# A transformer layer on eight cores: feed-forward tile 0 prepared inside the last attention units, SBUF laid out anew

### Which function is being tuned?

```python
# x: (16, 2048, 1024) f32, so 4096 rows per core
qkv = x @ qkv_w + qkv_b                        # 16 heads of 64
local  = softmax over the last 128 keys (banded, block 256)
pooled = x.reshape(B, 64, 32, D).mean(2)       # 64 latent tokens
remote = latent_attention(x @ rq_w, pooled @ rkv_w) @ rout_w
gate   = sigmoid(local @ gl_w + remote_h @ gr_w)
mixed  = gate * local + (1 - gate) * remote_h
x = layernorm(x + mixed @ out_w + out_b)
# feed-forward: activations rounded to 8 bits by row, weights to -1, 0, 1
g = silu(act_quant(x) @ wq(w_gate).T)          # 1024 -> 4096
u = act_quant(x) @ wq(w_up).T
x = layernorm(x + act_quant(g * u) @ wq(w_down).T)   # 4096 -> 1024
```

### Which lines change?

- The SBUF buffers are placed anew: ys, the ring of weights, the two halves of xqT, yscr, xqTM, qt, mx and pm, which tile 0 needs, lie over attention buffers whose last reader is early (wq, wk, wrq, xb, xhT, bo, bv among them), and inner lies from the weight staging buffer (slab) on.
- Rows of tile 0 are loaded at step 114 and their statistics, normalisation, quantisation and transposes are done between steps 116 and 128, one block of 128 rows every three steps. The first four ring slots (1 MB each) are loaded at step 120.
- Chunks 0 to 8 of tile 0's gate and up products, with their silu, inner and running maximum, are issued in steps 128 to 133 (v = 16); two output projections of unit 14 move one step back, and unit 15's four mixes all go to step 132.
- The down weights are quantised in tile 0's chunks 11 to 31 (21 of them) and tile 1's chunks 0 to 10 (11 of them), where all 32 lay in tile 0. PSUM banks follow an explicit list of uses.

```diff
+
+
+FILL_END = [[("at", 0, -1)],
+            [("lpv", 0, -1), ("o", 2, -2), ("o", 3, -2)],
+            [("r", 0, -1), ("r", 1, -1), ("r", 2, -1), ("r", 3, -1)],
+            [("lt", 1, -1)],
+            [("g", 0, -1), ("g", 1, -1), ("g", 2, -1), ("g", 3, -1)],
+            [],
+            [],
+            [("o", 0, -1), ("o", 1, -1)]]
+ROW_S = 8 * (NU - 2) + 4
+EARLY = {0: (0,), 2: (1, 2), 3: (3,), 4: (4, 5, 6, 7), 5: (8,)}
+N_EARLY = 9
+DOWN_C = 11
+
+
+def row_at(s, lag):
+
+    n = s - ROW_S - lag
+    return (n // 3,) if n % 3 == 0 and 0 <= n // 3 < QG else ()
+
+
+def fill_order():
+
+    out = []
+    for v in range(-2, NU + 2):
+        for j, step in enumerate(FILL_END if v == NU else FILL):
+            out += [(kind, part, v + du) for kind, part, du in step if 0 <= v + du < NU]
+            out += [("yt", t, 0) for t in row_at(8 * v + j, 3)]
+    return out
+
+
+FILLS = fill_order()
+FILL_AT = {f: n for n, f in enumerate(FILLS)}
 
 LEAVES = {"x": ("a_x", 2), "q": ("a_q", 4), "k": ("v_k", 4), "v": ("v_v", 4), "rq": ("v_rq", 1),
           "rkv": ("v_rkv", 1), "ls": ("v_lsub", 1), "at": ("a_at", 1), "lpv": ("a_lpv", 1),
...
+
+def down_chunk(i, c):
+
+    if i == 0 and c >= DOWN_C:
+        return (NGU + c - DOWN_C,)
+    if i == 1 and c < DOWN_C:
+        return (NGU + 32 - DOWN_C + c,)
+    return ()
 
...
     base = (nc.sbuf_base + 63) // 64 * 64
-    base = place(base, [("ident", 128, BF16), ("identf32", 128, F32), ("ones32", 128, F32),
-                        ("mcols", 8, F32), ("cols", 4, F32)])
+    base = place(base, [
+        ("ident", 128, BF16), ("identf32", 128, F32), ("ones32", 128, F32), ("mcols", 8, F32),
+        ("cols", 4, F32), ("scale2", 8, F32), ("cst", 8, F32), ("bst", 24, F32), ("ymv", 2, F32),
+        ("yq", 4, F32), ("yrs", 1, F32), ("omv", 8, F32), ("ors", 4, F32)])
     place(base, [
-        ("wq", 8192, BF16), ("wk", 8192, BF16), ("wv", 8192, BF16), ("wo", 8192, BF16),
-        ("wrq", 2048, BF16), ("wrk", 2048, BF16), ("wrv", 2048, BF16), ("wrout", 2048, BF16),
-        ("wgl", 128, BF16), ("wgr", 128, BF16), ("xb", 2048, BF16), ("xhT", 4096, BF16),
...
+                if s == ROW_S - 2:
+                    e.wait_ge(sm["t_q"], 4 * NU)
+                    for t in range(QG):
+                        s_y1(e, 0, t)
+                if s == 8 * (NU - 1):
+                    e.wait_ge(sm["t_v"], 4 * NU)
+                    for m in range(NR):
+                        s_ring(e, m)
+                if s == 8 * NU + 2:
+                    for t in range(QG):
+                        s_y1(e, 1, t)
         assert n == NCH + NGU
...
                 e.wait_ge(sm["t_dn"], 64 * i + 16 * (sg + 1))
         kind, i, sg = RINGSEQ[n]
+        if kind == "gu" and i == 0:
+            for r in range(4):
+                e.wait_ge(sm["tw%d" % r], 2 * (sg + 1) * 16)
         if kind == "dn" and i == 0 and sg == 0:
             for r in range(4):
...
     def sync_ffn(e):
-        e.wait_ge(sm["t_v"], 4 * NU)
-        for r in range(4):
-            e.wait_ge(sm["tw%d" % r], NGU // 4 * 16)
         for g in range(2):
             e.wait_ge(sm["y1_st%d" % g], NU * 16)
-        for n in range(NR):
-            s_ring(e, n)
-        for t in range(QG):
-            s_y1(e, 0, t)
         n = NR
-        for t in range(QG):
-            s_y1(e, 1, t)
         for i in range(NTILE):
...
-                    if last:
+                    if last and v != NU:
                         t_o(e, v - 2, 2)
                         t_o(e, v - 2, 3)
...
+                    if v == NU:
+                        t_o(e, v - 2, 2)
+                        t_o(e, v - 2, 3)
...
+                for t in row_at(s, 3):
+                    t_yT(e, 0, t)
+                if v == NU:
+                    for c in EARLY.get(j, ()):
+                        t_gu(e, 0, c, 0)
 
...
+    def t_gu(e, i, c, n):
+
+        bs = bank_s(i)
+        if c == 0:
+            e.wait_ge(sm["a_yt"], QG * i + QG)
+        if i == 0 and c == 0:
+            e.wait_ge(sm["a_exp"], NS)
+        if i == 0 and c == 1:
+            e.wait_ge(sm["a_pt"], NS)
+            e.wait_ge(sm["v_nrm"], NS)
+        if c % 4 == 0:
+            t_ring(e, n + c // 4)
+        seg = ring_slot(n + c // 4)
+        for h in range(2):
+            if c >= 2:
+                e.wait_ge(sm["a_silu" if h == 0 else "v_in"], 32 * i + c - 1)
+            elif i >= 2:
+                e.wait_ge(sm["v_e0"], QG * (i - 2) + QG)
+            og = 2 * c + h
+            for k in range(8):
+                mm = e.matmul(pf(bs + og % 4),
+                              seg[:, ((og % 8) * 8 + k) * 128:((og % 8) * 8 + k + 1) * 128],
+                              xqT(i)[:, k * 512:(k + 1) * 512], start=(k == 0), stop=(k == 7))
+            mm.then_inc(sm["t_gu"], 1)
+
     def t_gate_up(e, i, n):
...
+        for c in range(N_EARLY if i == 0 else 0, 32):
+            t_gu(e, i, c, n)
...
                         v_k(e, v + 1, 1)
-                if j == 4:
+                if j == 4 and v == NU:
+                    for i in range(4):
+                        v_gu(e, 0, 4 + i)
+                        v_mix(e, v - 1, i)
...
                     v_p1(e, 2 * s)
+                for t in row_at(s, 0):
+                    v_y_stats(e, 0, t)
+                for t in row_at(s, 1):
+                    v_y_norm(e, 0, t)
+                    v_y_max(e, 0, t)
+                for t in row_at(s, 2):
+                    v_y_quant(e, 0, t)
+                if v == NU and j != 4:
+                    for c in EARLY.get(j, ()):
+                        v_gu(e, 0, c)
...
+            e.wait_ge(sm["v_qm"], 32 * (i - 1) + c + 1)
+        if n == 0:
+            e.wait_ge(sm["a_p2"], NGU)
+        if n == 8:
+            for r in range(4):
+                e.wait_ge(sm["tw%d" % r], NGU // 4 * 16)
...
     def vector_ffn(e):
-        for t in range(QG):
-            v_rows(e, 0, t)
...
                     a_tape(e, k)
+                for t in row_at(s, 2):
+                    a_y1n_store(e, 0, t)
+                for t in row_at(s, 3):
+                    a_yT(e, 0, t)
+                if s == NS - 1:
+                    table(e, SILU_ID)
+                if v == NU:
+                    for c in EARLY.get(j, ()):
+                        a_gu(e, 0, c)
 
...
+    def a_gu(e, i, c):
+        n = 32 * i + c
+        for k in down_chunk(i, c):
+            if k == NGU:
+                e.wait_ge(sm["t_o"], 4 * NU)
+                for m in range(4):
+                    a_down_load(e, k + m)
+            else:
+                a_down_p2(e, k - 1)
+        e.wait_ge(sm["t_gu"], 2 * n + 1)
+        if n >= 2:
+            e.wait_ge(sm["v_in"], n - 1)
+        e.activation(A("sg")[:, (c % 2) * 512:(c % 2 + 1) * 512], pf(bank_s(i) + (2 * c) % 4),
...
 
     def g_rstd(e, out, var):
```

More of the change, by code:

```diff
@@ L57 @@
         [("o", 0, -1), ("o", 1, -1), ("lt", 0, 0)]]
-FLAT = [f for fs in FILL for f in fs]
-NF = len(FLAT)
+FILL_END = [[("at", 0, -1)],
[22 more added lines that the diff above has]
+FILL_AT = {f: n for n, f in enumerate(FILLS)}
 LEAVES = {"x": ("a_x", 2), "q": ("a_q", 4), "k": ("v_k", 4), "v": ("v_v", 4), "rq": ("v_rq", 1),
           "rkv": ("v_rkv", 1), "ls": ("v_lsub", 1), "at": ("a_at", 1), "lpv": ("a_lpv", 1),
[L63 to L69, removed]
+          "r": ("v_r", 4), "lt": ("a_lt", 2), "g": ("a_th", 4), "o": ("v_y1", 4),
+          "yt": ("a_yt", 4)}
 def fill_bank(kind, part, u):
-    return 4 + fill_number(kind, part, u) % 4
+    return 4 + FILL_AT[kind, part, u] % 4
 def fill_before(kind, part, u):
[L78 to L86, removed]
+    n = FILL_AT[kind, part, u] - 4
+    if n < 0:
+        return None
+    k, p, w = FILLS[n]
+    nm, per = LEAVES[k]
+    return nm, per * w + p + 1
+def down_chunk(i, c):
[4 more added lines that the diff above has]
+    return ()
 def p2_chunks(s):
@@ L240, in build_program @@
-    place(base, [
[L241 to L246, removed]
+        ("wq", 8192, BF16), ("wk", 8192, BF16), ("wv", 8192, BF16), ("wrq", 2048, BF16),
@@ new lines, in build_program @@
+        ("xb", 2048, BF16), ("xhT", 4096, BF16), ("qT", 4096, BF16), ("bo", 1024, F32),
+        ("bv", 1024, F32), ("kT", 4096, BF16), ("slab", 4096, F32), ("slab8", 4096, FP8),
+        ("wrk", 2048, BF16), ("wrv", 2048, BF16), ("vT", 4160, BF16), ("latmask", 1024, BF16),
+        ("poolT", 1024, BF16), ("newer", 128, U8), ("brv", 256, F32), ("acc", NCH, F32),
+        ("pools", 64, F32), ("rkbd", 256, BF16), ("rvbd", 256, BF16), ("rqT", 512, BF16),
+        ("lsm", 512, F32), ("lp", 512, BF16), ("lattnT", 512, BF16), ("latoT", 512, BF16),
@@ new lines, in build_program @@
+        ("P", 1536, BF16), ("PT", 1024, BF16), ("PTm", 2048, BF16), ("localQ", 2048, BF16),
+        ("localT", 2048, BF16), ("mixT", 2048, BF16), ("hr", 2048, BF16), ("d", 2048, F32),
+        ("th", 2048, BF16), ("wrout", 2048, BF16), ("wo", 8192, BF16), ("res", 2048, F32),
```

(122 more changed lines are left out.)

### Where does the old version spend its time?

The page is one execution under the profiler, slowest core; times in us unless marked ns, Lnnn a source line. Parts: engine busy times, 40 slices in busy tenths (PEclk is TensorE's granted clock), DMA queues, the critical chain, the costliest instruction groups (busy, mean ns, idle before and its releaser), DMA issues.

```text
span 2390.2 us, 42409 instructions; the slowest of 8 cores (2370.2 to 2390.2 us)
## 1 busy us (share of the span) xinstructions
PE 2146.8 (90%) x13474; PEld 1144.7 (48%) x13474; DVE 1682.4 (70%) x2862; ACT 764.1 (32%) x1474; POOL 452.9 (19%) x576
## 2 busy tenths in 40 slices
PE   4789888989999863698999999999999999999997
PEld 3455665655666531343444444444444444444442
DVE  3788787888777873576885875876857858728672
ACT  1466665666656550253210211201201202201100
POOL 0133333545545541231000000000000000000000
PEclk9899999999999986799999999999999999999997
DMA  9877776445554434684242332332333332313312
GB/s 273 214 197 217 212 199 182 114 132 152 147 166 134 126 106 155 214 249 174 89 177 98 140 136 95 133 141 98 143 130 124 129 118 88 124 71 113 117 67 92
DMA packets 91686, 345.77 MB, mean 145 GB/s; under 512 B 10704, under 2 KB 23376, under 8 KB 77136
## 3 DMA queue, kind: packets, MB, share of 16 engines
q1 hardware_dynamic: 58896, 269.05, 34.5%
q10 hardware_dynamic: 27648, 62.93, 7.3%
q0 software_dynamic: 4928, 11.08, 3.3%
HBM read 291.18 MB, written 62.91 MB: 148 GB/s over the span
## 4 chain that ended last, share of the span: by engine, by line
PE 71%; DVE 9%; DVEq 6%; issue 5%; DMA 4%; ACT 2%; POOL 1%; SPq 1%; ACTq 0%; POOLq 0%
PE ps L753 31%; PE ps L802 19%; PE ps L459 6%; PE ps L634 5%; PE ps L470 2%; DMA slab<-tff 2%; DVEq L995 2%; DVE pm L1232 2%; DVE d L993 1%; DVEq L871 1%; PE ps L609 1%; PE ps L481 1%; PE ps L536 1%; PE ps L519 1%; PE ps L554 1%
## 5 line engine op out<-in xcount | busy, mean ns | idle before, releaser
L753 PE MATMUL ps<-xqT,ring 128*128 128x512 bf16 x4096 | 897.3, 381 | 14.4 <-DVE inner L1206 9.1
L753 PEld LDWEIGHTS ps<-xqT,ring 128*128 128x128 fp8e4 x4096 | 399.7, 98 | 498.2 <-issue 28.7
L1520 ACT ACTIVATE sg<-ps,mcols 128x512 f32<-128x512 f32 x256 | 175.9, 687 | 1015.6 <-PE ps L753 938.1
L802 PE MATMUL ps<-ring,q 128*128 128x512 fp8e4 x2048 | 458.3, 387 | 1.6 <-ACT xqT L1483 1.6
L802 PEld LDWEIGHTS ps<-ring,q 128*128 128x128 bf16 x2048 | 202.9, 99 | 251.2 <-issue 46.2
L1206 DVE TENSOR_TENSOR inner<-sg,ps 128x512 f32<-128x512 f32 x256 | 174.9, 684 | 186.5 <-PE ps L753 168.0
L1232 DVE TENSOR_REDUCE pm<-inner 128x512 f32<-128x2048 f32 x56 | 206.4, 3686 | 2.6 <-DVE inner L1206 2.4
L1369 ACT ACTIVATE P<-ps,nmax 128x128 bf16<-128x128 f32 x512 | 146.5, 376 | 167.0 <-DVE nmax L872 166.2
L1178 DVE TENSOR_TENSOR qt<-inner,sxbc 128x512 f32<-128x512 f32 x256 | 175.0, 684 | 4.6 <-issue 0.5
L1191 DVE TENSOR_SCALAR q<-qt 128x512 bf16<-128x512 f32 x256 | 107.4, 420 | 89.1 <-PE ps L802 89.0
L1635 POOL TENSOR_TENSOR ors<-omv,cols 128x1 f32<-128x1 f32 x32 | 12.8, 401 | 803.7 <-DVE omv L1290 803.7
(11 more groups left out here) (153 smaller groups left out, 2517.5 us busy)
## 6 DMA issues: line engine op xcount, KB each, us to landing
ring<-tape SPq DMA_DIRECT2D x96, 1024.0 KB, 4.8
slab<-tff SPq DMA_DIRECT2D x160, 512.0 KB, 5.7
res<-xin SPq DMA_DIRECT2D x32, 512.0 KB, 5.6
y1d<-res SPq DMA_DIRECT2D x32, 512.0 KB, 6.0
ys<-y1d SPq DMA_DIRECT2D x32, 512.0 KB, 8.8
y1nd<-ys ACTq DMA_DIRECT2D x32, 512.0 KB, 2.9
dslab<-tff ACTq DMA_DIRECT2D x32, 512.0 KB, 7.1
yb<-y1nd SPq DMA_DIRECT2D x32, 512.0 KB, 8.2
```

Of the source, the lines that this page charges most:

```text
L753: mm = e.matmul(pf(bs + og % 4), seg[:, ((og % 8) * 8 + k) * 128:((og % 8) * 8 + k + 1) * 128], A("xqT")[:, (i % 2) * 4096 + k * 512:(i % ...
L802: mm = e.matmul(pf(bk + t), A("q2")[:, kk * 512 + t * 128:kk * 512 + (t + 1) * 128], seg[:, (kk % 16) * 512:(kk % 16 + 1) * 512], start=(k ...
L1520: e.activation(A("sg")[:, (c % 2) * 512:(c % 2 + 1) * 512], pf(bank_s(i) + (2 * c) % 4), AF.Silu, scale=A("mcols")[:, 0:1]).then_inc(sm["a ...
```

### How fast was the old version?

| what | value |
|---|---|
| median of three runs | 2378.91 us |
| span of the profiled execution, core 0, the slowest | 2390.2 us |
| spans of the eight cores | 2370.2 to 2390.2 us |
| busy PE, DVE, ACT, POOL | 2146.8 (90%), 1682.4 (70%), 764.1 (32%), 452.9 (19%) us |
| PE busy tenths in 40 slices of 59.8 us | 4789888989999863698999999999999999999997 |
| chain that ended last | PE 71%, DVE 9%, DVEq 6%, issue 5%, DMA 4% |
| issue of a 512 KB load of down weights (dslab<-tff) to landing | 7.1 us |

### What was predicted before the run?

The prediction took a serial chain between attention and feed-forward, with TensorE nearly idle, as the bound. Gains of 55 + 33 us less 16, 18, 4 and 3 gave 47 us, so 2332 us, range 2314 to 2353.

### Did it help?

Run time went down by 1.6%.

The changed kernel takes 2341.47 us (median of four runs, 2339.66 to 2343.47) beside 2378.95 us for the kernel before (median of four): 37.5 us less, a ratio of 0.9843 with a 95% interval of 0.983 to 0.9856.

The account below looks back on a forecast made before the run.

Parts of the forecast that it names:

- the main cause: Between attention and feed-forward: a serial chain of store, row load and VectorE row work leaves TensorE nearly idle for 55 us.
- 88 us gross: Gross gain: 55 us from removing the gap plus 33 us from moving nine gate chunks ahead of attention's end.
- Attention's stretch by the row work: Last two full units: 21 us of row work on already busy VectorE stretches them by 16 us.
- The drain's stretch by the chunks: Attention's drain: 33 us of chunks, with two VectorE maxima of 3.69 us, lengthen it by about 18 us.
- The down weights: Chunk 11: loading starts from an empty buffer, first load needs 7.1 us; ScalarE and TensorE lose about 4 us.
- Tile 1 and later: Eleven down chunks in tile 1 and the earlier ring loads may cost 3 us.
- The danger named for the other side: Attention: weight chunks queue behind row and ring loads, stretching last units over 60 us more, about 2390 us; slower: chance 0.03.

### Why was the prediction right in range, and where it was off?

Forecast was 2332 us, in a range of 2314 to 2353, from 2378.9: 47 us less. Measured were 2341.47 us, 37.5 us less. What the forecast said of the main cause held; one term of the sum was mis-sized, the drain. The drain is the stretch from attention's last exponential to its last output projection; times of phases below are medians over the eight cores.

- The main cause. Before, TensorE had next to nothing to do between the last output projection and the first gate matmul: store, load of tile 0's rows, four blocks of row work in series, 55.2 us. Doing the rows in attention's last units takes this away. With the nine gate chunks put back behind the drain and the rows still early, the kernel took 2339.4 us (ratio to before 0.9834), as fast as the change itself (0.9843): the early rows, with their loads and the ring loads moved ahead of the gap, are the whole of the measured gain.
- The forecast was 88 us gross, 55 for the gap and 33 for nine chunks; read after the fact 55.2 and, by the same price of 29.77/8 us a chunk, 33.5. That price holds a part at the lower clock: with the granted clock at 1.00 a chunk takes 3.45 us, nine take 31.
- Attention's stretch by the row work: forecast 16 us, measured 14.3 us (last exponential at 900.3 in place of 886.0 us). About half of it is shown to be VectorE's time for the rows: with the chunks back and most of the row work moved from attention into the drain, the last exponential came 7 us sooner, the drain grew by 6.3 us, and the kernel took 2340.2 us, as before the move. The other 6.5 us stayed, part of the row work and all ring loads being still ahead of it.
- The drain's stretch by the chunks: forecast 18 us, measured 25.7 us. This is the step that was mis-sized. The forecast counted 11 us of idle TensorE and 6 us of low clock as free for the chunks, and had VectorE's two maxima only as work, not as a delay of attention's own chain. The free time is there only if the order on the other engines lets the chunks in: the mix that the last output projections need stood on VectorE behind chunk 7's product, a maximum of 3.66 us and row statistics of the next tile, so TensorE first waited 4.84 us and then ran its next eight matmuls in 3.57 us in place of 1.89. With only that mix put first the drain was 7.4 us shorter, 18.3 us above the kernel before and so at the forecast, and the kernel took 2333.7 us (ratio 0.9807).
- The down weights: forecast 4 us, measured 5.4 us between last output projection and tile 0's scales, most of it a wait of TensorE of 3.15 to 5.12 us on five of the eight cores. With their first loads issued two chunks sooner it was gone (98.5 in place of 104.0 us, ratio 0.9805). Three 1 MB ring loads, held until the last store had landed, were issued from 1 us ahead of them on, and the first 512 KB took 12.8 us to its use, beside 7.1 us in the kernel with the nine chunks put back and 7.0 us when issued ahead of the ring loads. The Trainium skill, in "DMA: Bandwidth & Descriptors", section "Issuing engines are not separate DMA queues", says that DMAs issued by different engines run on the same 16 DMA engines and interleave; the trace agrees, since ScalarE's load took 12.8 us beside SyncE's.
- Tile 1 and later: forecast 3 us, measured 2.0 us.
- So the nine chunks, worth 33 us in the forecast less 18 for the drain, brought nothing in this form: 33.5 less 25.7 and less 5.4 leaves 2.4 us, and the direct comparison none (2341.47 against 2339.4 us without them). With the mix put first and the down weights loaded two chunks sooner they brought 11 us (2328.18 against 2339.4 us).
- The danger named for the other side, weight chunks queued behind ring loads, exists but was hidden by the row work: in the change GpSimd waited 0.5 us for such a chunk, with the rows moved away 8.93 us.

What stays open: how long attention's end would be with the ring loads moved and the rows left alone, and the 4 us between the sum of the phases (41.3 us) and the timed difference (37.5 us). The profiled execution of the kernel before was longer than its timed ones (2390.2 us against a median of 2378.95), which may account for them; this is not shown.

### What carries over to other kernels?

Here the serial hand-over between two stages was worth its whole length, 55 us, and preparing the next stage's input early cost 14 us of stretch for 21 us of work on VectorE, the engine that bound attention's end. To fill a drain with matmuls was worth only what the in-order queues of the other engines let through. When work is threaded into a drain, put every instruction that the drain's own chain waits for ahead of the filler on each engine, above all ahead of long reductions. And look at what is issued at the instant the drain ends: loads needed at once should not follow megabytes that are not.

### What did the runs show of the hardware?

- In the change TensorE waited 4.84 us for the last mix with no matmul to do, and its granted clock was then down: eight 128x512 matmuls took 3.57 us against 1.89 us later, with a clock of 1.00 over the ten microseconds up to 950 us and of 0.66 over the ten from 950 us (a mix of its levels of 1.2 and 2.4 GHz); the same happened with the chunks back, where the wait was 7.49 us and the next eight took 3.57 us. The Trainium skill, in "TensorE: Matmul & The Clock Gate", section "Part 1: The HAM clock gate", says that the throttled state is the default and that activity releases it, and the trace agrees. With the wait taken out the drain was 7.4 us shorter.
- The wait for a load was set by what the issuing engine had to issue before it: VectorE waited 14.06 us for rows whose load SyncE issued behind a residual load that it held for 18 us, and did not wait when the same rows were issued seven steps sooner.
